# RWKV layers, attention and an FP4 feed-forward: paired layernorm statistics, k and r mixed from one difference, RWKV sums on GpSimd

**Trace summary.** One profiled execution on the slowest core, in us unless ns is written; L12 is line 12 of the kernel. 1 busy time (PEld: TensorE's weight loads), 2 busy tenths in 40 slices (PEclk: granted clock), 3 DMA queues, 4 the chain that ended last, 5 costly groups with the idle time before them and its releaser, 6 DMA issues.

```text
span 1519.6 us, 25652 instructions
## 1 busy us (share of the span) xinstructions
PE 1399.2 (92%) x7629; PEld 974.9 (64%) x7629; DVE 1394.5 (92%) x3506; ACT 1345.9 (89%) x2529; POOL 1129.0 (74%) x1364
## 2 busy tenths in 40 slices
PE   2578899999999999999999999999999999889997
PEld 1235566666666666666666666666767887556777
DVE  4999999999999999999999999889999567799994
ACT  5789899999999999999998999788888888878884
POOL 7899987777777777777776777779988434368773
PEclk9799999999999999999999999999999999999999
DMA  7000000000000000000000000000100000000001
GB/s 213 0 1 1 1 1 1 1 2 30 1 2 1 1 1 1 1 1 1 2 1 2 1 1 2 23 27 22 29 1 2 1 1 1 1 8 21 22 29 35
DMA packets 26939, 18.70 MB, mean 12 GB/s; under 512 B 1072, under 2 KB 26160, under 8 KB 26800
## 3 DMA queue, kind: packets, MB, share of 16 engines
q1 hardware_dynamic: 26800, 17.05, 3.8%
HBM read 12.85 MB, written 4.19 MB: 11 GB/s over the span
## 4 chain that ended last, share of the span: by engine, by line
DVE 60%; PE 20%; issue 9%; POOL 5%; ACT 5%; DVEq 0%; DMA 0%; SPq 0%; ACTq 0%; POOLq 0%
DVE ln_st L217 6%; DVE aa L341 4%; DVE pp L300 4%; DVE bb L327 3%; DVE ps L335 3%; DVE xc L406 3%; DVE ps L347 3%; DVE sq L353 2%; DVE ln_mv L222 2%; DVE d L308 2%; DVE ps L315 2%; DVE ps L359 2%; DVE hsc L250 2%; PE ps L1194 2%; DVE p L366 2%
## 5 line engine op out<-in xcount | busy, mean ns | idle before, releaser
L1139 PEld LDWEIGHTS ps<-W,kf 128*128 128x128 f32 x2048 | 249.2, 193 | 62.8 <-issue 54.9
L1122 PE MATMUL ps<-xk,W 128*128 128x512 f32 x512 | 263.0, 595 | 5.2 <-ACT kf L866 5.2
L1139 PE MATMUL ps<-W,kf 128*128 128x128 f32 x2048 | 250.9, 276 | 2.1 <-ACT kf L873 1.4
L666 POOL TENSOR_TENSOR p<-p,rc 128x512 f32<-128x512 f32 x64 | 84.3, 1317 | 147.3 <-ACT rc L840 147.3
L1074 PE MATMUL ps<-h,W 128*128 128x512 f32 x256 | 142.7, 640 | 35.8 <-DVE rc L372 32.5
L757 ACT ACTIVATE z<-X,ln_rs 128x128 f32<-128x128 f32 x384 | 162.4, 491 | 8.0 <-POOL ln_rs L617 7.1
L1037 PEld LDWEIGHTS ps<-idn,z 128*128 128x128 f32 x664 | 80.7, 143 | 119.6 <-issue 89.9
L866 ACT ACTIVATE kf<-ps 128x512 f32<-128x512 f32 x256 | 146.6, 603 | 3.6 <-PE ps L1122 3.6
L660 POOL TENSOR_SCALAR er<-d,vec 128x512 f32<-128x512 f32 x64 | 136.5, 2132 | 6.4
L873 ACT ACTIVATE kf<-kf 128x1024 f32<-128x1024 f32 x128 | 136.2, 1064 | 0.0
L615 POOL TENSOR_TENSOR ln_rs<-ln_rs,mhalf 128x4 f32<-128x4 f32 x128 | 135.8, 1061 | 0.0
(11 more groups left out here) (177 smaller groups left out, 4147.6 us busy)
## 6 DMA issues: line engine op xcount, KB each, us to landing
X<-x_in SPq DMA_DIRECT2D x16, 256.0 KB, 6.8
xi<-x_in SPq DMA_DIRECT2D x16, 256.0 KB, 2.8
out<-X SPq DMA_DIRECT2D x16, 256.0 KB, 2.3
W<-weights SPq DMA_DIRECT2D x4, 832.0 KB, 8.3
W<-fp4w SPq DMA_DIRECT2D x1, 560.0 KB, 3.7
row<-rows SPq DMA_DIRECT2D x1, 192.0 KB, 2.8
wqkv<-qkv SPq DMA_DIRECT2D x1, 96.0 KB, 6.0
idn<-ident SPq DMA_DIRECT2D x1, 64.0 KB, 3.2
```

The costliest lines, as they stand in the source:

```text
L1122: e.matmul((pF0, pF1)[f % 2][:, :], w_of(r, WCK + f), xk[r % 2][:, :], start=True, stop=True).then_inc(kf_mm[f], 1)
L1139: last = e.matmul(chunk(pKV, j), kf[r % 3][:, f, j * 128:(j + 1) * 128], w_of(r, WCV + f), start=f == 0 and j == 0, stop=f == 3, skip_grou ...
```

**Timings so far.**

| what | before |
|---|---|
| time, median of 3 runs | 1524.4 us (1522.15 to 1526.31) |
| profiled execution, its time | 1521.05 us |
| profiled execution, its span | 1519.6 us |
| busy over the span: PE / DVE / ACT / POOL | 92% / 92% / 89% / 74% |
| busy in 100 us of the first feed-forward (1000 to 1100): PE / DVE / ACT / POOL | 90.6 / 95.5 / 83.8 / 87.0 us |
| chain that ended last: DVE / PE / issue / POOL / ACT | 60% / 20% / 9% / 5% / 5% |
| mean granted TensorE clock, share of full speed | 0.982 |

**Reference program.**

```python
for l in range(4):                       # on all 16 blocks
    h = layernorm(x, ln1_w[l], ln1_b[l]); hh = time_shift(h)
    xk = h * tmk[l] + hh * (1 - tmk[l])  # xv, xr alike with tmv, tmr
    k, v, sr = xk @ Wk.T, xv @ Wv.T, sigmoid(xr @ Wr.T)
    x = x + (sr * wkv(time_decay[l], time_first[l], k, v)) @ Wo.T
    h = layernorm(x, ln2_w[l], ln2_b[l]); hh = time_shift(h)
    xk, xr = h * cmk + hh * (1 - cmk), h * cmr + hh * (1 - cmr)
    x = x + sigmoid(xr @ Wcr.T) * (square(relu(xk @ Wck.T)) @ Wcv.T)

def fp4_quant_dequant(x):                # blocks of 16 along the last axis
    scale = maximum(max(abs(xb)) / 6.0, 1e-12)
    idx = searchsorted(_MID, abs(xb / scale))
    return _GRID[idx] * sign(xb) * scale
```

**Patch.**

- Layernorm statistics: one `bn_stats` reads two chunks of 128 interleaved (chunk a, chunk b, chunk a, ...). The instruction keeps even and odd elements apart, so its six results are count, mean and summed squares of either chunk. The `bn_aggr` step goes; GpSimd's `rsqrt` divides by 128.
- k and r: GpSimd forms `dh1 = h - shifted h` once; VectorE forms `xt = dh1 * tmk + shifted h` and `sr = dh1 * tmr + shifted h`. `keys` is one matmul instead of two; ScalarE's two copies and GpSimd's sum for r go.
- `add_den` and `add_num` go from VectorE (in PSUM) to GpSimd (in SBUF).
- `rest2` goes: ScalarE normalises all four chunks of the second layernorm. `init_affine` (first 16 blocks) goes from GpSimd to VectorE.
- FP4 rounding: `max(|y|, FLOOR)` is formed inside VectorE's two operations, so ScalarE's second (Relu) pass goes; the constant of the inverse scale is folded into the scale. `down` starts on a bank into which ScalarE copies X (`put_x`), instead of with four identity matmuls.
- All four lists are reordered and the lags lengthened: the layer's last step runs at lag 15 instead of 14, the feed-forward starts one tick later and its last step runs at lag 9 instead of 8.

```diff
             def stats(g, n, src):
...
-                for j in range(NT):
-                    last = e.bn_stats(st[:, j, :], chunk(src, j))
-                last.then_inc(*own.next())
                 w.wait_ge(g.nr, n - g.size + 1)
-                w.wait_ge(*own.so_far())
-                for j in range(NT):
-                    last = e.bn_aggr(mv[:, j, :], st[:, j, :])
-                last.then_inc(g.aggr, 1)
+                for k in range(NT // 2):
+                    last = e.bn_stats(g.st[n % g.size][:, 2 * k:2 * k + 2, :].rearrange("p a s -> p (a s)"),
+                                      src[:, k * 256:(k + 1) * 256].rearrange("p (a c) -> p c a", a=2))
+                last.then_inc(g.stats, 1)
...
+            def mix_t(r):
...
+                    e.scalar_tensor_tensor(out=xt[r % 2][:, :], in0=dh1[r % 2][:, :], scalar=v_of(r, TMK), in1=h1[r % 2][:, 0:T],
+                                           op0=ALU.mult, op1=ALU.add).then_inc(xt_done, 1)
...
+            def mix_rt(r):
...
+                    e.scalar_tensor_tensor(out=sr[r % 3][:, :], in0=dh1[r % 2][:, :], scalar=v_of(r, TMR), in1=h1[r % 2][:, 0:T],
+                                           op0=ALU.mult, op1=ALU.add).then_inc(xr_done, 1)
...
-                    e.tensor_tensor(pK[:, :], er[r % 2][:, :], bb[r % 2][:, 0:T], ALU.add).then_inc(den_done, 1)
...
-                    e.tensor_tensor(pO[:, :], pO[:, :], aa[r % 2][:, 0:T], ALU.add).then_inc(num_done, 1)
...
         def gpsimd():
+            def sub_dh1(r):
...
+                    e.tensor_tensor(dh1[r % 2][:, :], h1[r % 2][:, 1:T + 1], h1[r % 2][:, 0:T], ALU.subtract).then_inc(dh1_done, 1)
...
+            def add_den(r):
...
+                    e.tensor_tensor(er[r % 2][:, :], er[r % 2][:, :], bb[r % 2][:, 0:T], ALU.add).then_inc(den_done, 1)
...
+            def add_num(r):
...
+                    e.tensor_tensor(rv[r % 2][:, :], rv[r % 2][:, :], aa[r % 2][:, 0:T], ALU.add).then_inc(num_done, 1)
...
         def scalar():
-            def parts_r(r):
...
-                    e.activation(sr[r % 3][:, :], h1[r % 2][:, 1:T + 1], ACT.Copy, scale=v_of(r, TMR))
-                    e.activation(hb[:, :], h1[r % 2][:, 0:T], ACT.Copy, scale=omt[:, 2, in_l(r):in_l(r) + 1]).then_inc(ra_done, 1)
...
-                    normalise(n_2, r, X[r % NB], z2[r % 2], 2)
+                    normalise(n_2, r, X[r % NB], z2[r % 2])
...
                     e.activation(pM, by_two(halves(hh[n % 3], k)), ACT.Abs, scale=STEP).then_inc(fh_m[k], 1)
-                    w.wait_ge(fh_m[k], 2 * n + 1)
-                    e.activation(pM, pM, ACT.Relu, bias=seed[:, 2:3]).then_inc(fh_m[k], 1)
...
         def tensor():
-                    project(r, WK, pK, k_done)
+                    e.matmul(pK[:, :], w_of(r, WK), xt[r % 2][:, :], start=True, stop=True).then_inc(k_done, 1)
...
-                        e.matmul(chunk(pX, j), idn[:, :], chunk(X[n % NB], j), start=True, stop=False)
```

More of the change, by code:

```diff
@@ L87, in __init__ @@
                 self.size = size
-                self.aggr, self.nr, self.z = [sem(f"{name}_{k}") for k in ("aggr", "nr", "z")]
-                self.st = ring(name + "_st", size, [128, NT, 6])
-                self.mv = ring(name + "_mv", size, [128, NT, 2])
+                self.stats, self.nr, self.z = [sem(f"{name}_{k}") for k in ("stats", "nr", "z")]
+                self.st = ring(name + "_st", size, [128, NT, 3])
                 self.rs = ring(name + "_rs", size, [128, 3, NT])
@@ L124, in hybrid_program @@
         dd, ed, er = ring("d", 2, [128, T]), ring("ed", 2, [128, 2, T]), ring("er", 2, [128, T])
-        rc, sq, ag = [ring(k, 2, [128, T]) for k in ("rc", "sq", "ag")]
-        dh = ring("dh", 2, [128, T])
-        xk, xc, cr = [ring(k, 2, [128, T]) for k in ("xk", "xc", "cr")]
+        rv, rc, ag = [ring(k, 2, [128, T]) for k in ("rv", "rc", "ag")]
+        dh1, dh2 = ring("dh1", 2, [128, T]), ring("dh2", 2, [128, T])
+        xt, xk, xc, cr = [ring(k, 2, [128, T]) for k in ("xt", "xk", "xc", "cr")]
         kf = ring("kf", 3, [128, 4, T])
@@ L159, in hybrid_program @@
         in_w, in_x = sem("in_w"), sem("in_x")
-        turned1, h1_done, k_done, v_mm, r_mm, ra_done, rx_done, sr_done = [sem(k) for k in (
-            "turned1", "h1", "k", "v_mm", "r_mm", "ra", "rx", "sr")]
+        turned1, h1_done, dh1_done, xt_done, xr_done, k_done, v_mm, r_mm, sr_done = [sem(k) for k in (
+            "turned1", "h1", "dh1", "xt", "xr", "k", "v_mm", "r_mm", "sr")]
         pp_done, d_done, args_done, argr_done, ed_done, er_done = [sem(k) for k in (
@@ L238, in prepare_layer @@
                 w.wait_ge(omt_done, 1)
-                for k in range(2):
-                    last = e.tensor_scalar(W2[:, l, k * 128:(k + 1) * 128], wk(k), omt[:, k, l:l + 1], None, ALU.mult)
-                last.then_inc(w_mixed, 1)
+                e.tensor_scalar(W2[:, l, :], wk(WV), omt[:, l:l + 1], None, ALU.mult).then_inc(w_mixed, 1)
                 e.tensor_scalar(wk(WO), wk(WO), -0.5 * LEAD, None, ALU.mult).then_inc(w_mixed, 1)
@@ L244, in prepare_layer @@
                 w.wait_ge(w_mixed, W_OPS * l + 1)
-                for k in range(2):
-                    e.tensor_scalar(wk(k), wk(k), vec[:, TMK + k, l:l + 1], None, ALU.mult).then_inc(w_mixed, 1)
+                e.tensor_scalar(wk(WV), wk(WV), vec[:, TMV, l:l + 1], None, ALU.mult).then_inc(w_mixed, 1)
             def block_max(am, values):
@@ L260, in weights_scales @@
                     w.wait_ge(fp4_here, 16)
-                    am, s, rs = [wsc[:, k, :] for k in range(3)]
+                    am, s = [wsc[:, k, :] for k in range(2)]
                     block_max(am, qw).then_inc(q_steps, 1)
@@ L287, in init_stats, with init_affine @@
                     stats(n_in, b, X[b])
+            def init_affine(b):
+                if 0 <= b < NB:
+                    w.wait_ge(small_here, 48)
+                    w.wait_ge(n_in.z, b + 1)
+                    e.tensor_tensor(by_tok(iz[b % 2]), by_tok(iz[b % 2]), to_toks(0), ALU.mult).then_inc(in_w, 1)
+                    w.wait_ge(in_w, b + 1)
+                    e.tensor_tensor(by_tok(X[b]), by_tok(iz[b % 2]), to_toks(1), ALU.add).then_inc(in_x, 1)
             def bn1(r):
@@ L371, in rwkv @@
                     w.wait_ge(u_done, r + 1)
-                    e.scalar_tensor_tensor(out=rc[r % 2][:, :], in0=pK[:, :], scalar=2.0, in1=sq[r % 2][:, :],
+                    e.scalar_tensor_tensor(out=rc[r % 2][:, :], in0=pK[:, :], scalar=2.0, in1=p[r % 2][:, :],
                                            op0=ALU.subtract, op1=ALU.mult).then_inc(rwkv_done, 1)
@@ L397, in mix_k @@
                     w.wait_ge(kf_mm[3], r - 1)
[L398 to L399 removed]
+                    w.wait_ge(dh2_done, r + 1)
+                    e.scalar_tensor_tensor(out=xk[r % 2][:, :], in0=dh2[r % 2][:, :], scalar=v_of(r, CMK), in1=h2[r % 2][:, 0:T],
                                            op0=ALU.mult, op1=ALU.add).then_inc(xk_done, 1)
@@ L404, in mix_r @@
                     w.wait_ge(cr_mm, r - 1)
-                    w.wait_ge(dh_done, r + 1)
-                    e.scalar_tensor_tensor(out=xc[r % 2][:, :], in0=dh[r % 2][:, :], scalar=v_of(r, CMR), in1=h2[r % 2][:, 0:T],
+                    w.wait_ge(dh2_done, r + 1)
+                    e.scalar_tensor_tensor(out=xc[r % 2][:, :], in0=dh2[r % 2][:, :], scalar=v_of(r, CMR), in1=h2[r % 2][:, 0:T],
                                            op0=ALU.mult, op1=ALU.add).then_inc(xc_done, 1)
@@ L481, in fh_inverse @@
                     e.reciprocal(hsc[n % 2][:, 0, :], hsc[n % 2][:, 1, :]).then_inc(fh_ri, 1)
-            def fh_under(n):
-                if n in range(2 * NB):
-                    w.wait_ge(fh_ri, n + 1)
-                    just_under(hsc[n % 2][:, 2, :], hsc[n % 2][:, 0, :]).then_inc(fh_rs, 1)
             def fh_add(n, k):
                 if n in range(2 * NB):
-                    w.wait_ge(fh_m[k], 2 * n + 2)
+                    w.wait_ge(fh_m[k], n + 1)
                     h = by_two(halves(hh[n % 3], k))
-                    e.scalar_tensor_tensor(out=h, in0=pM, scalar=FLOOR, in1=h, op0=ALU.add, op1=ALU.add).then_inc(fh_t[k], 1)
+                    e.scalar_tensor_tensor(out=h, in0=pM, scalar=FLOOR, in1=h, op0=ALU.max, op1=ALU.subtract).then_inc(fh_t[k], 1)
             def fh_sub(n, k):
@@ L497, in fh_sub @@
                     h = by_two(halves(hh[n % 3], k))
-                    e.scalar_tensor_tensor(out=h, in0=h, scalar=FLOOR, in1=pM, op0=ALU.subtract, op1=ALU.subtract).then_inc(fh_q[k], 1)
+                    e.scalar_tensor_tensor(out=h, in0=pM, scalar=FLOOR, in1=h, op0=ALU.max, op1=ALU.subtract).then_inc(fh_q[k], 1)
             def a_bn(n):
@@ L548, in vector @@
                 a_max(att_job(t - 6), 0)
-                mul_rv(t - 7)
-                bn2(t - 9)
-                fx_inverse(ffn_job(t - 2))
-                mul_s1(t - 7)
-                fh_max(ffn_job(t - 5))
+                fx_add(ffn_job(t - 4))
```

(172 more changed lines are left out.)

332 lines of the change are left out of this document (107 added, 225 removed).

**Outcome.** The kernel needs nearly the same time, 0.27% less.

The changed kernel takes 1519.8 us (median of 16 runs, 1518.24 to 1521.86) against 1524.5 us before: a ratio of 0.9973, 95% interval 0.9965 to 0.998. The profiled executions differ by less, 1519.3 against 1519.6 us of span. So a change that rewrote all four lists gained 0.3%. The traces show two large differences of opposite sign.

The account below looks back on a forecast made before the run. The prediction took the largest of four nearly equal engine loads to bound each layer round: 13.5 us, saving 45 us over 64 rounds. Feed-forward gained about 20, a deeper pipeline gave back 12: 1524 minus 53, 1471 us, range 1440 to 1505.

Parts of the forecast that it names:

- the four loads: Layer stage, work per round after the change: VectorE 12.6 us, TensorE 13.2, ScalarE 13.3, GpSimd 13.2 plus its waits.
- the moved sums: GpSimd in the layer stage: one 1.27 us sum goes and three such operations come, from 10.7 to 13.2 us a round.
- Its statistics: VectorE's two layernorm statistics per round: aggregates and half the stats instructions go, 0.5 us off each, 1.0 us a round.
- its four mixes: VectorE in the layer stage: two mixes arrive at 0.74 us each and cancel two sums that leave for GpSimd.
- The step that failed: Layer stage: the new round is the largest of four loads; with loads of 12.6 to 13.3 us, 13.5 us expected.
- gaining 45: Layer stage: a round 0.7 us shorter, times 64 rounds, saves 45 us.
- The prediction's way to the slower side: Layer stage: two new GpSimd sums run slowly beside VectorE, GpSimd needs 15 us a round, kernel about 1570 us; slower: 0.08.
- The late stages: Feed-forward stages: statistics gain for 32 jobs and one ScalarE rounding pass less per half, about 20 us saved.
- the deeper pipeline: Whole kernel: a pipeline one round deeper gives back some 12 us of the gain.

**Why the prediction was wrong.**

The prediction said 1471 us, in a range of 1440 to 1505; it is 1519.8 us. Two terms of its sum were wrong, in opposite directions.

**Three of the four loads were right.** TensorE was to have 13.2 us a round; it is busy for 269.46 of 300 us, 13.4 us of a 14.87 us round. ScalarE, to have 13.3, has 13.4. GpSimd was to have 13.2 and its waits, and the moved sums run at the 1.27 us that they were priced at; without the 1.68 us for which its small instructions are held, its round is 13.19 us. VectorE was to have 12.6 and has 13.6 (274.13 of 300 us). Its statistics did lose their 0.5 us each: two instructions start to start in 0.67 us where statistics and aggregates took 1.18. But its four mixes, taken at 0.74 us each, take 0.76 to 1.15, 0.73 us more together.

**The step that failed** was to take the largest of four loads as the round: it gave 13.5 us, 0.7 less than before, and so only 0.3 us for all that GpSimd's 13.2 would wait. It assumed that VectorE and GpSimd work side by side. Here they do not, where VectorE reads two tensors in SBUF. The main cause of the measured outcome: in each round of the changed kernel four GpSimd instructions take 3.35 us in a row of five such VectorE operations and 1.67 us elsewhere, and since GpSimd is now the full engine, its 13.2 us become the round of 14.87, against 14.17 before. The layers lost 31.3 us instead of gaining 45. That is 45 times the 0.70 us, not 64 times: the first rounds, of 15 to 17.5 us, took about as long in both kernels. With the two mixes in that row cut to a quarter the round fell to 14.12 us and the kernel took 1484.4 us, though GpSimd's instructions were untouched; with the same VectorE time taken from operations that read PSUM the round stayed at 14.87. And with VectorE's row cut up by order alone, GpSimd's rounds took 14.31 us where its eight small instructions took 4.45, and 15.57 where they took 5.70: the rest of its round is 9.9 us in both, as in the changed kernel (14.87 and 5.02).

The Trainium skill, SBUF — State Buffer, section Who interferes with whom, says that a VectorE instruction with two SBUF inputs contends with a GpSimd instruction that reads SBUF, over ports that one of them holds exclusively. The traces agree: a GpSimd instruction of 0.20 us took 0.76 in the changed kernel and 2.02 with GpSimd's numerator sum shortened, and one of 0.23 us took 1.89 with VectorE's row cut up, each ending with VectorE's scan. By that rule the change adds to the contention on both sides, and the program's names in the trace say where: the time mix's two mixes (`xt`, `sr`) are new two-SBUF operations, and with the sums in SBUF the product `er,rc` and the gated product `sr,rv` read two tensors there, where each had one in PSUM. Two others went (the sum `er,bb` and the product `sq,p`), so that VectorE ran five such operations a round before, at most two in a row, and runs seven now, five of them in a row. That the two conversions made the row long is read from the lists; no run put them back alone.

The signs were in the trace of before, in GpSimd's timeline:

```profile
602.91 0.23 POOL L613 TENSOR_SCALAR ln_rs<-ln_mv 128x4 f32<-128x4 f32 x1
...
611.39 0.81 POOL L613 TENSOR_SCALAR ln_rs<-ln_mv 128x4 f32<-128x4 f32 x1
```

One and the same small instruction took 0.23 us and, in every steady round, 0.81 us beside VectorE's product `sq,p` of two SBUF tensors (611.44 to 612.12 us); and the scalar operation, 2.00 us at its shortest, took 2.15. It cost nothing then, as GpSimd had a quarter of its time free. The prediction's way to the slower side named slow GpSimd work beside VectorE and a round of 15 us, close to the 14.87 measured, but on the wrong instructions: it priced the two new sums, which kept their 1.27 us, and left out the small ones. So the closeness is luck.

**The late stages were mis-sized.** They were to gain 20 us and give back 12 for the deeper pipeline; they gained 31.6. Of the 12 nothing shows at the front: the first sum onto x that ends a layer starts at 142.0 us before and at 141.7 after. With ScalarE's second rounding pass put back alone the late stages took 16.9 us more and the kernel 15.2, as ScalarE turned as full as VectorE and VectorE's waits for the pass grew from 5.6 to 16.8 us. The prediction had counted VectorE's statistics and named the pass without a price of its own. What the rest, about half, divides into (statistics, the constant folded into the scale, X copied by ScalarE instead of through four matmuls, the order) was not run.

So the small net is not a change without effect: 31.3 us lost in the layers and 31.6 gained behind them. That the two nearly cancel is a coincidence.

**What to carry to other kernels.**

Before work goes to an engine that looks free, look for instructions of one form on it that take several lengths, and at what the other engine reads at those moments: a hold is free while the engine has slack, and becomes the round when it has none. Where VectorE and GpSimd overlap, count VectorE operations with two SBUF inputs as time that small GpSimd instructions may not get; look whether one operand can stay in PSUM, and whether such operations must stand in a long row. Neither is a recipe that paid here: the first was not run, cutting the row up shortened the held instructions from 3.35 to 2.37 us while others were held instead (1528.4 us), and moving GpSimd's small instructions elsewhere cost 4% (1581.6 us). And read the loads by stage: here one page average would have hidden a loss and a gain of 31 us each.

**What the hardware showed that was not expected.**

A GpSimd instruction of four elements per partition, 0.20 us when free, was held for 2.02 us, across the ends of two VectorE operations until the third was over (616.24 to 618.26): it does not always get in between two of them. That was with GpSimd's numerator sum shortened; in the changed kernel others did get in. With VectorE's row cut up, the same root took 2.08 us in one round and 3.33 us in the next, from one order of both lists and nearly one moment: its second instruction began 0.06 us ahead of VectorE's gated product (600.97 and 601.03) and took 0.23 us, and in the next round 0.05 us ahead (615.29 and 615.34) and took 1.89. And the hold goes both ways: VectorE's mixes, 0.74 us before, took 1.60 and 1.68 us where they met GpSimd's 512-column operations, with both inverse roots moved. What decides who goes first was not run.
